# Layer two's expert tiles handled in twos

## The chip, the cores and the metric

The kernel runs on one core of a Trainium2 chip. The metric is the device time of one execution in microseconds (us). Before the change the median of three runs is 450.36 us (449.4 to 452.46).

## The reference

The model has two layers on 1024 tokens of 256 numbers. Each layer is `x + s * silu(ffn(xn))`, with `xn` the normalised rows and `s` an attention of them: causal softmax attention in layer one, a linear attention with elu, a layernorm and a gate in layer two. The change is in the feed-forward part of layer two, a mixture of 32 experts, 4 chosen by each token, beside a shared part:

```
g = jnp.einsum('th,ehi->eti', x, w_gate)      # h = 256, i = 96
u = jnp.einsum('th,ehi->eti', x, w_up)
hmid = jax.nn.silu(g) * u
routed = jnp.einsum('eti,te,eih->th', hmid, combine, w_down)
return (shared + routed).reshape(b, s, h)
```

Everything is computed in fp32.

## The kernel before, in words

**Layout.** The kernel routes the tokens: each of the 4096 pairs of token and expert gets a slot, the slots are sorted by expert and cut in tiles of 128 rows. In layer two an expert begins on a half tile, so a tile has 64 rows of one expert and 64 of another; there are 48 such tiles (`NT1`).

**One tile of layer two** goes through these steps. GpSimd gathers its 128 rows of 256 numbers from DRAM by an indirect DMA (`gather`, L524) into one of four buffers `xg`. TensorE transposes them (`turn`, L1034, two transposes), ScalarE copies the result out of PSUM (L699). TensorE multiplies by gate and up weights (`up`, L1052 for the first 64 rows, L1054 for the other 64, products of 64 columns of the array that run side by side). ScalarE takes the Silu (L711), VectorE the product (L1539). TensorE transposes the 96 hidden columns (`turn_h`, L1065), VectorE copies them out (L1562). TensorE multiplies by the down weights (`down`, L1087 and L1089, again in halves of 64 columns). ScalarE weighs the rows (`weigh`, L720), SyncE stores them (L442). The second half's weights are copied by VectorE into small buffers ahead of the products (L1550 gate and up, L1556 down).

**Order.** Each engine runs its own program in order; semaphores tie them. `run_steps` (L342) writes that order out: a stage is (lag, every, work), and in step u an engine runs, in the order of its list, each stage on item u - lag where that is a multiple of `every`. On TensorE the list of layer two is turn(t), up(t - 1), turn_h(t - 2), down(t - 3), one tile a step (L1131). GpSimd's loop of gathers is not in `run_steps`: gather(t) waits until tile t - 4 has been turned.

**Rows that ride along.** The same stage prepares the attention of layer two, eight blocks of rows: VectorE adds three biases to block i (`row_bias`, L1572), ScalarE takes its Silu (`row_silu`, L747, the instruction at L750) and raises `s_e`, and GpSimd multiplies it by gains and shifts (`gate_row`, L565 and L567). The bias steps come at 6i, 6i + 1, 6i + 2, the Silu at tile step 6i + 3, last in ScalarE's list. GpSimd's part stands between two gathers:

```
for t in range(4, s.NT):
    gather(t)
    ...
    if s.n == 1 and t >= 8 and (t - 8) % 6 == 0:
        gate_row((t - 8) // 6)
...
def gate_row(i):
    ...
    po.wait_ge(s_e, i + 1)
```

After the stage TensorE goes on with the shared part (L1249), and GpSimd gathers the weighed rows back (L574). In layer one the tiles run through the same helper functions, with L1046 and L1083 as products.

Of the kernel before, what the change touches and what calls it, by code (L numbers as in the profile page):

```python
# [74 lines left out]
def build_program(nc, x, consts, wqkv0, wo0, wr0, rb0, gub0, dnb0, gu0, dn0,  # L75
# [4 lines left out]
    with ctx:  # L80
# [81 lines left out]
        gu_second = [bias_bf[:, :].bitcast(f32), til[:, 1536:1920]]  # L162
        dn_second = [wo0_sb[0:F1, n, :] for n in range(2)]
# [186 lines left out]
        def run_tiles(s, stages, rows=()):  # L350

            body = 8 if s.n else 4

            def slot4(work):
                return lambda t, j: work(t, t % 4)

            tile_stages = [(lag, every, slot4(work)) for lag, every, work in stages]
            run_steps(s.NT, body, tile_stages + (list(rows) if s.n else []))
# [266 lines left out]
        def _(ac):  # L625
# [67 lines left out]
            def tiles(s):  # L693
# [7 lines left out]

                def gate(t, j):
                    if s.n == 0:
                        ac.wait_ge(s.g_ready, t + 1)
                        ac.activation(sig[:, j % 2, 0:s.F], gbuf[:, j % 2, :], ACT.Sigmoid, scale=ALPHA)\  # L705
                          .then_inc(s.sig_ready, 1)
                    else:
                        ac.wait_ge(s.gu_done, t + 1)
                        if t >= 2:
                            ac.wait_ge(s.h_ready, t - 1)  # L710
                        ac.activation(sig[:, j % 2, 0:s.F], ps[:, 2 + j % 2, 0:s.F], ACT.Silu)\  # L711
                          .then_inc(s.sig_ready, 1)

                def weigh(t, j):
                    ac.wait_ge(s.y_done, t + 1)
# [4 lines left out]
                    ac.activation(ybuf[:, j, :], ps[:, 6 + j % 2, 0:D], ACT.Copy, scale=wtile[:, t:t + 1])\  # L720
# [133 lines left out]
        def _(pe):  # L854
# [159 lines left out]
            def tiles(s):  # L1014
# [13 lines left out]

                def turn(t, j):
# [7 lines left out]
                def up(t, j):  # L1037
                    if t >= 2:
                        pe.wait_ge(s.u_ready if s.n == 0 else s.h_ready, t - 1)
                    b0, w = 2 + j % 2, 2 * s.F  # L1040
                    pe.wait_ge(s.xgT_ready, t + 1)
                    if s.n == 0:
                        pe.wait_ge(s.w_full[j], (t + (4 - j)) * 4)
                        for m in range(4):
                            for k in range(KD):
                                mm = pe.matmul(ps[:, b0, m * P:(m + 1) * P], gw[:, j, k * w + m * P:k * w + (m + 1) * P],  # L1046
                                               xgT[:, j % 2, k, :], start=(k == 0), stop=(k == KD - 1))
                    else:
                        pe.wait_ge(s.gu_copied, t + 1)
                        e = pe.snap(now[j], min_val=0, max_val=s.E - 1)  # L1050
                        for k in range(KD):
                            pe.matmul(ps[0:HALF_ROWS, b0, 0:w], xgT[:, j % 2, k, 0:HALF_ROWS], gu[:, bass.ds(e * (KD * w) + k * w, w)],  # L1052
                                      start=(k == 0), stop=(k == KD - 1))
                            mm = pe.matmul(ps[HALF_ROWS:P, b0, 0:w], xgT[:, j % 2, k, HALF_ROWS:P], gu_second[j % 2][:, k * w:(k + 1) * w],  # L1054
                                           start=(k == 0), stop=(k == KD - 1))
                    mm.then_inc(s.gu_done, 1)

                def turn_h(t, j):
                    if t == 0:
                        pe.wait_ge(s.wide_read, NTT)  # L1060
                    pe.wait_ge(s.h_ready, t + 1)
                    if t >= 2:
                        pe.wait_ge(s.hT_ready, t - 1)
                    for k in range(s.KF):
                        mm = pe.transpose(ps[0:s.FP, 4 + j % 2, k * P:(k + 1) * P], ubuf[:, j % 2, k * s.FP:(k + 1) * s.FP], ident)  # L1065
                    mm.then_inc(s.hT_done, 1)

                def down(t, j):
                    if t == 0 and s.n == 0:
# [5 lines left out]
                    if t == 0 and s.n == 0:  # L1075
                        pe.wait_ge(s_dn0, 80)
                    pe.wait_ge(s.h_ready if s.n == 0 else s.hT_ready, t + 1)
                    if s.n == 1:
                        pe.wait_ge(s.dn_copied, t + 1)
                    e = pe.snap((now if j == 0 else before)[j], min_val=0, max_val=s.E - 1)  # L1080
                    if s.n == 0:
                        for k in range(s.KF):
                            mm = pe.matmul(ps[:, 6 + j % 2, 0:D], hT[0:s.FP, j % 2, k, :],  # L1083
                                           dn[0:s.FP, bass.ds(e * (s.KF * D) + k * D, D)],
                                           start=(k == 0), stop=(k == s.KF - 1))
                    else:
                        pe.matmul(ps[0:HALF_ROWS, 6 + j % 2, 0:D], hT[0:F1, j % 2, 0, 0:HALF_ROWS], dn[0:F1, bass.ds(e * D, D)],  # L1087
# [750 lines left out]
```

## Time and profile before

| | |
|---|---|
| median of 3 runs | 450.36 us (449.4 to 452.46) |
| the profiled execution, its own time | 447.87 us |
| its span, first to last instruction | 446.1 us |
| mean granted TensorE clock | 0.996 of full speed |
| TensorE matmuls busy | 428.8 us (96%) |
| VectorE, ScalarE, GpSimd busy | 339.2, 237.2, 227.9 us |
| first `turn` of layer two to the first shared product after the stage | 282.59 to 382.29 us |

The profile is one execution on the chip. PE is TensorE's matmuls, PEld its weight loads, DVE VectorE, ACT ScalarE, POOL GpSimd, SP SyncE. Times are us from the start of the span; matmuls are pipelined, so that their durations overlap and the distance between starts tells the pace. A wait is put down to the instruction that released it; "issue" is time in which the engine waited for nothing that the profile shows.

### The profile page before, as it was taken

The numbers are of one execution on the slowest core, as the hardware profiler recorded it, in microseconds if no ns is written. First come the engines' busy times: TensorE is split into PE (matmuls) and PEld (weight loads), VectorE is DVE, ScalarE is ACT, GpSimd is POOL, SyncE is SP. The second block draws the span as 40 slices with busy tenths as digits, with TensorE's granted clock in tenths as the row PEclk, the third lists the DMA queues.
The fourth block names the chain that finished last, engine by engine and source line by source line (L and its number), as shares of the span: only waits on it lengthen the run. The fifth ranks groups of instructions, "written<-read, shape, count | busy, mean of one in ns | idle before, by whom it ended". The sixth has DMA issues, their size and how long they took to land.

```text
span 446.1 us, 10373 instructions
## 1 busy us (share of the span) xinstructions
PE 428.8 (96%) x3213; PEld 311.8 (70%) x3213; DVE 339.2 (76%) x1191; ACT 237.2 (53%) x620; POOL 227.9 (51%) x224
## 2 busy tenths in 40 slices
PE   8999999999999999899999899999999999999996
PEld 4757899889999999567666685555454555466684
DVE  5886799988877666789999988776566566444896
ACT  3383233354433443999999636455555555723721
POOL 2123678777743330477875100776666663377720
PEclk9999999999999999899999999999999999999999
DMA  8947888889999994298779760334344443233322
GB/s 249 405 141 276 305 276 277 248 250 296 301 301 296 298 304 150 67 227 193 155 192 233 293 195 1 83 108 138 124 143 129 129 135 95 88 102 107 95 72 71
DMA packets 42276, 84.20 MB, mean 189 GB/s; under 512 B 7136, under 2 KB 27104, under 8 KB 41584
## 3 DMA queue, kind: packets, MB, share of 16 engines
q1 hardware_dynamic: 30656, 60.99, 41.7%
q0 software_dynamic: 9936, 20.85, 18.2%
q10 hardware_dynamic: 1632, 1.71, 1.2%
q8 instruction: 28, 0.46, 0.4%
q14 instruction: 24, 0.20, 0.1%
HBM read 65.81 MB, written 15.60 MB: 182 GB/s over the span
## 4 chain that ended last, share of the span: by engine, by line
PE 80%; DVE 14%; issue 2%; DMA 2%; SPq 1%; ACT 1%; POOL 0%; DVEq 0%
PE ps L1046 15%; PE ps L1052 8%; PE ps L1083 7%; PE ps L1249 6%; PE ps L1087 6%; PE ps L1034 5%; PE ps L1172 5%; PE ps L1147 3%; PE ps L902 3%; PE ps L1260 3%; PE ps L1065 3%; PE ps L905 2%; PE ps L886 2%; PE ps L1217 2%; DVE til L1601 2%
## 5 line engine op out<-in xcount | busy, mean ns | idle before, releaser
L524 POOL DMA_INDIRECT til<-xn_rows,gidx x95 | 95.2, 1002 | 112.4 <-PE ps L1034 68.3
L1046 PEld LDWEIGHTS ps<-til,experts 128*128 128x128 f32 x752 | 90.9, 192 | 6.1 <-DVE til L1525 3.3
L1046 PE MATMUL ps<-til,experts 128*128 128x128 f32 x752 | 91.9, 275 | 2.2 <-DVE til L1525 1.5
L699 ACT ACTIVATE til<-ps 128x256 f32<-128x256 f32 x95 | 36.4, 383 | 104.1 <-PE ps L1034 103.3
L773 ACT ACTIVATE til<-til,mxs 128x128 f32<-128x128 f32 (+1 forms) x128 | 49.0, 454 | 0.0
L1083 PE MATMUL ps<-experts,til 128*128 x188 | 48.4, 381 | 0.0
L720 ACT ACTIVATE til<-ps,wtile 128x256 f32<-128x256 f32 x95 | 44.5, 468 | 2.0 <-PE ps L1089 1.7
L1052 PE MATMUL ps<-experts,til 128*64 x192 | 41.4, 338 | 0.0
L1601 DVE CUSTOM_DVE_ANT_0 til<-ps,cst 128x128 f32<-128x128 f32 (+1 forms) x128 | 37.8, 352 | 4.4 <-PE ps L1147 3.7
L1034 PE MATMUL ps<-cst,til 128*128 128x128 f32 x190 | 38.8, 286 | 0.0
L1034 PEld LDWEIGHTS ps<-cst,til 128*128 128x128 f32 x190 | 21.9, 142 | 18.5 <-issue 18.5
L1083 PEld LDWEIGHTS ps<-experts,til 128*128 128x128 f32 x188 | 32.1, 190 | 2.8 <-issue 0.3
L1522 DVE TENSOR_SCALAR til<-ps,bcol 128x128 f32<-128x128 f32 x47 | 16.4, 348 | 21.6 <-PE ps L1046 21.5
L1172 PE MATMUL ps<-cst,til 128*128 128x128 f32 x192 | 28.8, 288 | 4.1 <-DVE til L1610 2.9
L587 POOL DMA_INDIRECT rou<-sorted_rows,slotu x16 | 20.2, 1261 | 22.7 <-DMA sorted_rows<-til 16.6
L1089 PE MATMUL ps<-wo,til 96*64 96x256 f32 x96 | 31.0, 405 | 0.0
L1087 PE MATMUL ps<-experts,til 96*64 x96 | 31.0, 404 | 0.0
L1172 PEld LDWEIGHTS ps<-cst,til 128*128 128x128 f32 x192 | 21.4, 145 | 13.2 <-issue 10.4
L1527 DVE SCALAR_TENSOR_TENSOR til<-til 128x256 f32<-128x256 f32 x47 | 28.4, 604 | 1.6
L1052 PEld LDWEIGHTS ps<-experts,til 128*64 128x64 f32 x192 | 22.4, 136 | 9.9 <-issue 7.9
L1533 DVE TENSOR_TENSOR til<-til 128x256 f32<-128x256 f32 x47 | 27.1, 576 | 2.6 <-ACT til L705 0.5
L705 ACT ACTIVATE til<-til 128x256 f32<-128x256 f32 x47 | 19.6, 418 | 17.4 <-DVE til L1523 17.3
(232 smaller groups left out, 926.1 us busy)
## 6 DMA issues: line engine op xcount, KB each, us to landing
experts<-in_gu SPq DMA_DIRECT2D x47, 512.0 KB, 5.4
sorted_rows<-til SPq DMA_DIRECT2D x95, 128.0 KB, 1.7
experts<-in_gu SPq DMA_DIRECT2D x8, 768.0 KB
experts<-in_dn SPq DMA_DIRECT2D x4, 1024.0 KB, 12.1
experts<-in_dn SPq DMA_DIRECT2D x8, 384.0 KB
til<-xn_rows,gidx POOLq DMA_INDIRECT x95, 3.1
experts<-att SPq DMA_DIRECT2D x44, 32.0 KB
xr<-in_x SPq DMA_DIRECT2D x2, 512.0 KB, 4.2
```

The costliest lines, as they stand in the source:

```text
L524: po.indirect_dma_start(xg[:, t % 4, :], None, xn_dram[s.n], bass.IndirectOffsetOnAxis(ap=gidx[:, t:t + 1], axis=0))\
L699: ac.activation(xgT[:, j % 2, :, :], ps[:, j % 2, 0:D].rearrange("p (k t) -> p k t", k=KD), ACT.Copy)\
L720: ac.activation(ybuf[:, j, :], ps[:, 6 + j % 2, 0:D], ACT.Copy, scale=wtile[:, t:t + 1])\
L773: ins = ac.activation(pr[h % len(pr)][:, cols], pr[h % len(pr)][:, cols], ACT.Exp, bias=mxs[:, h % len(pr), tt:tt + 1], scale=-1.0)
L1034: mm = pe.transpose(ps[:, j % 2, k * P:(k + 1) * P], xg[:, j, k * P:(k + 1) * P], ident)
L1046: mm = pe.matmul(ps[:, b0, m * P:(m + 1) * P], gw[:, j, k * w + m * P:k * w + (m + 1) * P], xgT[:, j % 2, k, :], start=(k == 0), stop=(k = ...
L1052: pe.matmul(ps[0:HALF_ROWS, b0, 0:w], xgT[:, j % 2, k, 0:HALF_ROWS], gu[:, bass.ds(e * (KD * w) + k * w, w)], start=(k == 0), stop=(k == K ...
L1083: mm = pe.matmul(ps[:, 6 + j % 2, 0:D], hT[0:s.FP, j % 2, k, :], dn[0:s.FP, bass.ds(e * (s.KF * D) + k * D, D)], start=(k == 0), stop=(k = ...
L1087: pe.matmul(ps[0:HALF_ROWS, 6 + j % 2, 0:D], hT[0:F1, j % 2, 0, 0:HALF_ROWS], dn[0:F1, bass.ds(e * D, D)], start=True, stop=True)
L1089: mm = pe.matmul(ps[HALF_ROWS:P, 6 + j % 2, 0:D], hT[0:F1, j % 2, 0, HALF_ROWS:P], dn_second[j % 2], start=True, stop=True)
L1172: mm = pe.transpose(ps[:, 4 + h % 2, n * P:(n + 1) * P], pr[h % len(pr)][:, n * P:(n + 1) * P], ident)
L1601: ve.tensor_tensor_reduce(out=pr[h % len(pr)][:, cols], in0=ps[:, h % 4, cols], in1=maskz[:, (1 - tt) * P:2 * P], scale=1.0, scalar=3.0e38 ...
```

## The change

Layer two's 48 tiles become 24 pairs. In each step TensorE turns both tiles of pair p (four transposes), turns the hidden columns of both tiles of pair p - 2 (two transposes), then runs the gate and up products of both tiles of pair p - 1 and the down products of both tiles of pair p - 2. ScalarE copies both turned tiles by one instruction, takes one Silu for both, and weighs the two tiles one after the other; VectorE forms one product for both, and copies both tiles' hidden columns by one instruction. The copies of the second half's weights stay one for a tile, with four buffers of each kind in place of two. `row_bias` and `row_silu` are called in steps of pairs, with `every` 3 in place of 6 and the same lags 0 to 3. The last four of the eight groups of weight placement come in one step. GpSimd's and SyncE's programs are not touched. Layer one keeps its order; its functions only lose the branches of layer two. The core of the diff:

```diff
-        gu_second = [bias_bf[:, :].bitcast(f32), til[:, 1536:1920]]
-        dn_second = [wo0_sb[0:F1, n, :] for n in range(2)]
+        xgT1 = til[:, 1024:2048].rearrange("p (s c k t) -> p s c k t", s=2, c=2, k=KD)
+        rows_h = til[:, 2048:2560].rearrange("p (s c n) -> p s c n", s=2, c=2)
+        sig1 = til[:, 2560:3072].rearrange("p (s c n) -> p s c n", s=2, c=2)
+        hT1 = til[0:F1, 3584:4096].rearrange("p (s c t) -> p s c t", s=2, c=2)
+        xn_free = xn[:, :, :].rearrange("p t n -> p (t n)")
+        gu_second = [xn_free[:, n * 384:(n + 1) * 384] for n in range(4)]
+        dn_second = [wo0_sb[0:F1, n, :] for n in range(2)] + [xn_free[0:F1, 1536 + n * D:1536 + (n + 1) * D] for n in range(2)]
...
-        def run_tiles(s, stages, rows=()):
-
-            body = 8 if s.n else 4
+        def run_tiles(s, stages):
 
             def slot4(work):
                 return lambda t, j: work(t, t % 4)
 
-            tile_stages = [(lag, every, slot4(work)) for lag, every, work in stages]
-            run_steps(s.NT, body, tile_stages + (list(rows) if s.n else []))
+            run_steps(s.NT, 4, [(lag, every, slot4(work)) for lag, every, work in stages])
+
+        def run_double_tiles(stages):
+
+            run_steps(NT1 // 2, NT1 // 2, stages)
...
+                def turn_two(p, j):
+                    ac.wait_ge(s.xgT_done, 2 * p + 2)
+                    if p >= 2:
+                        ac.wait_ge(s.gu_done, 2 * p - 2)
+                    ac.activation(xgT1[:, p % 2, :, :, :], ps[:, p % 2, :].rearrange("p (c k t) -> p c k t", c=2, k=KD), ACT.Copy)\
+                      .then_inc(s.xgT_ready, 1)
...
+                def gate_two(p, j):
+                    ac.wait_ge(s.gu_done, 2 * p + 2)
+                    if p >= 2:
+                        ac.wait_ge(s.h_ready, p - 1)
+                    ac.activation(sig1[:, p % 2, :, 0:F1], ps[:, 2 + p % 2, 0:4 * F1].rearrange("p (c n) -> p c n", c=2)[:, :, 0:F1], ACT.Silu)\
+                      .then_inc(s.sig_ready, 1)
+
+                def weigh_two(p, j):
+                    for t in (2 * p, 2 * p + 1):
+                        weigh(t, t % 4)
...
                 def weigh(t, j):
-                    ac.wait_ge(s.y_done, t + 1)
+                    ac.wait_ge(s.y_done, t + 1 if s.n == 0 else t // 2 * 2 + 2)
...
+                    y = ps[:, 6 + t % 2, 0:D] if s.n == 0 else ps[:, 6 + t // 2 % 2, t % 2 * D:(t % 2 + 1) * D]
+                    ac.activation(ybuf[:, j, :], y, ACT.Copy, scale=wtile[:, t:t + 1])\
                       .then_inc(s.y_ready, 1)
...
-                    run_tiles(s, [(0, 1, turn), (0, 1, last_wide), (4, 1, weigh), (1, 1, gate)], [(3, 6, row_silu)])
+                    run_double_tiles([(0, 1, turn_two), (0, 1, last_wide), (1, 1, gate_two), (2, 1, weigh_two), (3, 3, row_silu)])
...
+                def experts_of_four(g, j):
+
+                    pe.load((now, before)[g % 2], texi[0:1, g * 4:g * 4 + 4])
+
+                def expert(t):
+
+                    return pe.snap((now, before)[t // 4 % 2][t % 4], min_val=0, max_val=s.E - 1)
+
+                def turn_two(p, j):
+                    if p >= 2:
+                        pe.wait_ge(s.xgT_ready, p - 1)
+                    for c in range(2):
+                        t = 2 * p + c
+                        pe.wait_ge(s.xg_full[t % 4], (t // 4 + 1) * 16)
+                        for k in range(KD):
+                            mm = pe.transpose(ps[:, p % 2, c * D + k * P:c * D + (k + 1) * P], xg[:, t % 4, k * P:(k + 1) * P], ident)
+                        mm.then_inc(s.xgT_done, 1)
+
+                def up_two(p, j):
+                    if p >= 2:
+                        pe.wait_ge(s.h_ready, p - 1)
+                    pe.wait_ge(s.xgT_ready, p + 1)
+                    w = 2 * F1
+                    for c in range(2):
+                        t = 2 * p + c
+                        at = slice(c * w, (c + 1) * w)
+                        pe.wait_ge(s.gu_copied, t + 1)
+                        e = expert(t)
+                        for k in range(KD):
+                            pe.matmul(ps[0:HALF_ROWS, 2 + p % 2, at], xgT1[:, p % 2, c, k, 0:HALF_ROWS], gu[:, bass.ds(e * (KD * w) + k * w, w)],
+                                      start=(k == 0), stop=(k == KD - 1))
+                            mm = pe.matmul(ps[HALF_ROWS:P, 2 + p % 2, at], xgT1[:, p % 2, c, k, HALF_ROWS:P], gu_second[t % 4][:, k * w:(k + 1) * w],
+                                           start=(k == 0), stop=(k == KD - 1))
+                        mm.then_inc(s.gu_done, 1)
+
+                def turn_h_two(p, j):
+                    if p == 0:
+                        pe.wait_ge(s.wide_read, NTT)
+                    pe.wait_ge(s.h_ready, p + 1)
+                    if p >= 2:
+                        pe.wait_ge(s.hT_ready, p - 1)
+                    for c in range(2):
+                        mm = pe.transpose(ps[0:F1, 4 + p % 2, c * P:(c + 1) * P], rows_h[:, p % 2, c, 0:F1], ident)
+                    mm.then_inc(s.hT_done, 1)
+
+                def down_two(p, j):
+                    if p >= 2:
+                        pe.wait_ge(s.y_ready, 2 * p - 2)
+                    if p == 1:
+                        pe.wait_ge(s.lists, 3)
+                    pe.wait_ge(s.hT_ready, p + 1)
+                    for c in range(2):
+                        t = 2 * p + c
+                        at = slice(c * D, (c + 1) * D)
+                        pe.wait_ge(s.dn_copied, t + 1)
+                        e = expert(t)
+                        pe.matmul(ps[0:HALF_ROWS, 6 + p % 2, at], hT1[:, p % 2, c, 0:HALF_ROWS], dn[0:F1, bass.ds(e * D, D)],
+                                  start=True, stop=True)
+                        mm = pe.matmul(ps[HALF_ROWS:P, 6 + p % 2, at], hT1[:, p % 2, c, HALF_ROWS:P], dn_second[t % 4],
+                                       start=True, stop=True)
+                        mm.then_inc(s.y_done, 1)
...
                 def up(t, j):
                     if t >= 2:
...
-                def turn_h(t, j):
+                def down(t, j):
...
                 def weights(t, j):
-                    for i in (((0, 1, 2), (3, 4), (5, 6, 7), ()), ((0, 1, 2, 3), (4, 5), (6, 7), ()))[s.n][t] if t < 4 else ():
+                    for i in (((0, 1, 2), (3, 4), (5, 6, 7), ()), ((0, 1, 2, 3), (4, 5, 6, 7), (), ()))[s.n][t] if t < 4 else ():
                         place_weights(s, i)
...
                 else:
-                    run_tiles(s, [(0, 1, turn), (0, 1, begin), (1, 1, up), (1, 1, weights), (0, 4, experts), (2, 1, turn_h), (3, 1, down)])
+                    run_double_tiles([(0, 1, turn_two), (0, 1, begin), (2, 1, turn_h_two), (0, 2, experts_of_four), (1, 1, up_two), (1, 1, weights),
+                                      (2, 1, down_two)])
 
...
                 def work(t, j):
-                    for i in ((range(6), (6, 7), ()), (range(4), (4, 5), (6, 7)))[s.n][t] if t < 3 else ():
+                    for i in ((range(6), (6, 7), ()), (range(4), (4, 5, 6, 7), ()))[s.n][t] if t < 3 else ():
                         weight_columns(i)
-                    if t == 3:
+                    if t == (3, 2)[s.n]:
                         ve.wait_ge(s.rank_done, 3 + NTT)
                         link(ve.tensor_reduce(wtile[:, 0:NT], ps[:, 7, D:D + 3 * NT].rearrange("p (a t) -> p t a", a=3), AX.X, ALU.add))
...
+                def gate_two(p, j):
+                    ve.wait_ge(s.sig_ready, p + 1)
+                    if p >= 2:
+                        ve.wait_ge(s.hT_done, p - 1)
+                    ve.tensor_tensor(rows_h[:, p % 2, :, 0:F], sig1[:, p % 2, :, 0:F],
+                                     ps[:, 2 + p % 2, 0:4 * F].rearrange("p (c n) -> p c n", c=2)[:, :, F:2 * F], ALU.mult).then_inc(s.h_ready, 1)
+
+                def copy_gate_up(p, j):
+                    if p == 0:
                         ve.wait_ge(s_w1, 256)
                         ve.wait_ge(s.lists, 2)
-                    if t >= 2:
-                        ve.wait_ge(s.gu_done, t - 1)
-                    if j == 0:
-                        ve.load(second[t // 4 % 2], texi[0:1, HALF_ROWS + t:HALF_ROWS + t + 4])
-                    e = ve.snap(second[t // 4 % 2][j], min_val=0, max_val=s.E - 1)
-                    ve.tensor_copy(gu_second[t % 2], gu1_sb[:, bass.ds(e * (KD * 2 * F), KD * 2 * F)]).then_inc(s.gu_copied, 1)
-
...
+                def copy_down(p, j):
+                    for t in (2 * p, 2 * p + 1):
+                        if t >= 4:
+                            ve.wait_ge(s.y_done, t - 3)
+                        e = ve.snap(second[t // 4 % 2][t % 4], min_val=0, max_val=s.E - 1)
+                        ve.tensor_copy(dn_second[t % 4], dn1_sb[:, bass.ds(e * D, D)]).then_inc(s.dn_copied, 1)
+
+                def turned_two(p, j):
+                    ve.wait_ge(s.hT_done, p + 1)
+                    if p >= 2:
+                        ve.wait_ge(s.y_done, 2 * p - 2)
+                    ve.tensor_copy(hT1[:, p % 2, :, :], ps[0:F, 4 + p % 2, 0:2 * P].rearrange("p (c t) -> p c t", c=2)).then_inc(s.hT_ready, 1)
 
...
                 else:
-                    run_tiles(s, [(-1, 1, copy_gate_up), (2, 1, turned), (1, 1, gate), (1, 1, copy_down), (0, 1, weights(s))],
-                              [(0, 6, row_bias(0)), (1, 6, row_bias(1)), (2, 6, row_bias(2))])
+                    run_double_tiles([(0, 1, copy_gate_up), (0, 1, weights(s)), (2, 1, turned_two), (1, 1, gate_two), (1, 1, copy_down),
+                                      (0, 3, row_bias(0)), (1, 3, row_bias(1)), (2, 3, row_bias(2))])
 
 
             link(ve.memset(ones_e[:, :], 1.0))
```

## Rows read from the trace of the kernel before

**Rows 1.** The page, busy time by engine, and granted clock in 40 slices.
```profile
PE 428.8 (96%) x3213; PEld 311.8 (70%) x3213; DVE 339.2 (76%) x1191; ACT 237.2 (53%) x620; POOL 227.9 (51%) x224
...
PEclk9999999999999999899999999999999999999999
```

**Rows 2.** Windows: stretch, its length, busy us of each engine, clock, DMA share, GB/s.
```profile
340.00:350.00 10.00, 10.00 (x79) 5.05 (x77) 6.29 (x23) 4.99 (x16) 6.78 (x8) 1.00 0.41 128
```

**Rows 3.** Waits of 290 to 378 us: who waited for whom, total, times, longest.
```profile
ACT til L699 <- PE ps L1034: 37.2, 44, 0.9
POOL til L524 <- PE ps L1034: 25.9, 31, 1.1
```

**Rows 4.** Timeline of TensorE, one tile: start, duration, engine, line, operation.
```profile
345.28 0.44 PE L1034 MATMUL ps<-cst,til 128*128 128x128 f32 x2
345.65 0.38 PE L1052 MATMUL ps<-experts,til 128*64 x1
...
346.19 0.33 PE L1052 MATMUL ps<-experts,til 128*64 x1
...
346.45 0.31 PE L1065 MATMUL ps<-cst,til 128*96 128x128 f32 x1
346.70 0.43 PE L1087 MATMUL ps<-experts,til 96*64 x1
...
346.96 0.38 PE L1087 MATMUL ps<-experts,til 96*64 x1
...
347.28 0.44 PE L1034 MATMUL ps<-cst,til 128*128 128x128 f32 x2
```

**Rows 5.** Timeline of TensorE after the last `turn`: `down`, then `up`.
```profile
378.96 0.38 PE L1087 MATMUL ps<-experts,til 96*64 x1
...
379.18 0.33 PE L1052 MATMUL ps<-experts,til 128*64 x1
...
379.35 0.32 PE L1052 MATMUL ps<-experts,til 128*64 x1
```

**Rows 6.** Timeline of TensorE in layer one's attention: six transposes in a row.
```profile
189.31 0.85 PE L1172 MATMUL ps<-cst,til 128*128 128x128 f32 x6 [0.25 <-DVE experts L1610]
```

**Rows 7.** Timeline of GpSimd: gathers, and blocks of rows between and after them.
```profile
283.35 1.00 POOL L524 DMA_INDIRECT til<-xn_rows,gidx  x1 [0.30 <-issue]
...
292.95 0.74 POOL L565 TENSOR_TENSOR rou<-att,lnb 128x256 f32<-128x256 f32 x1
293.77 0.73 POOL L567 TENSOR_TENSOR att<-att,experts 128x256 f32<-128x256 f32 x1
294.66 0.98 POOL L524 DMA_INDIRECT til<-xn_rows,gidx  x1
...
375.42 0.73 POOL L565 TENSOR_TENSOR stk<-att,lnb 128x256 f32<-128x256 f32 x1 [4.44 <-ACT att L750]
```

**Rows 8.** The gathers of L524: issue to landing, all 95.
```profile
DMA to landing us min/median/max: 2.7/3.1/6.2
```

**Rows 9.** Groups of ScalarE, 284 to 384 us: count, busy, mean ns, idle before.
```profile
L750 ACT ACTIVATE att<-att 128x512 f32<-128x512 f32 x8 | 5.0, 623 | 0.6 <-DVE att L1572 0.6
L645 ACT ACTIVATE att<-ps 128x512 f32<-128x512 f32 x1 | 0.6, 597 | 1.1 <-PE ps L905 1.1
```

**Rows 10.** Timeline of ScalarE: a `weigh`, and what follows without a wait.
```profile
292.36 0.47 ACT L720 ACTIVATE til<-ps,wtile 128x256 f32<-128x256 f32 x1 [0.22 <-DVE wtile L1502]
292.73 0.24 ACT L711 ACTIVATE til<-ps 128x96 f32<-128x96 f32 x1
```

**Rows 11.** Timeline of TensorE: its idle time ahead of layer one's attention.
```profile
182.29 0.94 PE L1147 MATMUL ps<-experts 16*128 16x128 f32 x16 [1.41 <-DVE mxs L1601]
```

**Rows 12.** Windows behind it, columns as in Rows 2.
```profile
183.00:184.00 1.00, 1.00 (x11) 0.84 (x5) 0.78 (x7) 1.00 (x4) 0.00 (x0) 0.61 0.00 0
...
185.00:186.00 1.00, 0.97 (x5) 1.00 (x6) 1.00 (x9) 1.00 (x4) 0.69 (x2) 0.50 0.30 70
186.00:187.00 1.00, 1.00 (x15) 0.67 (x17) 0.50 (x1) 1.00 (x4) 0.70 (x2) 0.68 0.25 82
```

More of the change, by code:

```diff
@@ L1038, in up @@
                     if t >= 2:
-                        pe.wait_ge(s.u_ready if s.n == 0 else s.h_ready, t - 1)
+                        pe.wait_ge(s.u_ready, t - 1)
                     b0, w = 2 + j % 2, 2 * s.F
                     pe.wait_ge(s.xgT_ready, t + 1)
[L1042 to L1050, printed above, removed]
+                    pe.wait_ge(s.w_full[j], (t + (4 - j)) * 4)
+                    for m in range(4):
                         for k in range(KD):
[L1052 to L1055, printed above, removed]
+                            mm = pe.matmul(ps[:, b0, m * P:(m + 1) * P], gw[:, j, k * w + m * P:k * w + (m + 1) * P],
+                                           xgT[:, j % 2, k, :], start=(k == 0), stop=(k == KD - 1))
                     mm.then_inc(s.gu_done, 1)
-                def turn_h(t, j):
+                def down(t, j):
                     if t == 0:
[L1060 to L1069, printed above, removed]
                         pe.wait_ge(s.wide_read, NTT)
@@ L1074, in down @@
                         pe.wait_ge(s.lists, 3)
-                    if t == 0 and s.n == 0:
+                    if t == 0:
                         pe.wait_ge(s_dn0, 80)
-                    pe.wait_ge(s.h_ready if s.n == 0 else s.hT_ready, t + 1)
-                    if s.n == 1:
-                        pe.wait_ge(s.dn_copied, t + 1)
+                    pe.wait_ge(s.h_ready, t + 1)
                     e = pe.snap((now if j == 0 else before)[j], min_val=0, max_val=s.E - 1)
[L1081 to L1087, printed above, removed]
-                                  start=True, stop=True)
-                        mm = pe.matmul(ps[HALF_ROWS:P, 6 + j % 2, 0:D], hT[0:F1, j % 2, 0, HALF_ROWS:P], dn_second[j % 2],
-                                       start=True, stop=True)
+                    for k in range(s.KF):
+                        mm = pe.matmul(ps[:, 6 + j % 2, 0:D], hT[0:s.FP, j % 2, k, :],
+                                       dn[0:s.FP, bass.ds(e * (s.KF * D) + k * D, D)],
+                                       start=(k == 0), stop=(k == s.KF - 1))
                     mm.then_inc(s.y_done, 1)
@@ L1541, in copy_gate_up @@
-                def copy_gate_up(t, j):
-                    if t == 0:
+                    gu = ps[:, 2 + j % 2, :].rearrange("p (m t) -> p m t", m=4)
+                    g2, u2 = (a[:, j % 2, :].rearrange("p (m t) -> p m t", m=2) for a in (gbuf, ubuf))
+                    ve.tensor_scalar(g2[:, 0, :], gu[:, 0, :], bcol[:, 0, t:t + 1], LIMIT, ALU.add, ALU.min)
+                    ve.tensor_scalar(g2[:, 1, :], gu[:, 1, :], bcol[:, 1, t:t + 1], LIMIT, ALU.add, ALU.min).then_inc(s.g_ready, 1)
@@ L1552, in copy_down @@
[L1552 to L1563 removed]
+                        ve.wait_ge(s.xT_done, NTT)
```

65 lines of the change are left out of this document (22 added, 43 removed).

## The prediction

> **What bounds the kernel now.** I read the page first: TensorE's matmuls are busy for 428.8 of 446.1 us, no other engine for more than 339.2, and the clock is granted in full in nearly every slice [rows 1]. The windows of the expert stage of layer two say the same from close by: in ten microseconds TensorE is busy for all ten, VectorE for 6.3, ScalarE for 5.0, GpSimd for 6.8 [rows 2]. The waits then show who is early: ScalarE and GpSimd wait for TensorE's `turn`, 44 and 31 times, and no wait of TensorE for them is among the long ones [rows 3]. So the stage goes by TensorE's own order, 2.00 us a tile from `turn` to `turn` [rows 4], 4.00 us for two.
>
> **What the grouping saves.** Inside the 2.00 us the starts lie closer where the kind of product stays. Products of 64 columns follow each other at 0.17 us in `up`, and even from `down` to `up` it is 0.22 us when no transpose comes between [rows 5]. Where the whole array takes over, the same steps are 0.26 (`up` to `turn_h`) and 0.32 us (`down` to `turn`), and from a whole-array transpose to the first product of 64 columns 0.25 us pass [rows 4], though transposes alone follow at (0.85 - 0.31) / 5 = 0.11 us [rows 4, 6]. Two tiles now have four such excursions to the whole array and back, the change leaves one. A pair step of the new order, added up: six transposes 5 x 0.11 + 0.25 = 0.80; eight starts of `up`, 0.54 to the fourth and 5 x 0.17 up to the first `down`, 1.39; four of `down`, 3 x 0.22 + 0.32 = 0.98. That is 3.17, say 3.2 us against 4.00: 0.8 us saved a pair. Ends: 0.5 (the array needs more of the drain than I read) and 0.9 (transposes hidden still better).
>
> **The fewer instructions of ScalarE and VectorE** are worth nothing by themselves: both have room. By rows 2 a pair costs VectorE 2.5, ScalarE 2.0 and GpSimd 2.7 us before the merging, all under 3.2. The one new short path is `up_two` to Silu to product to `turn_h_two`: TensorE has 0.98 of `down` and some 0.45 of four transposes before it needs the result, 1.4 us. A weigh of 256 columns takes 0.47 us [rows 10] and bounds the Silu of 192; the same for the product and two hand-overs at 0.08, as between the two GpSimd steps [rows 7], make 1.1 us. It is covered, with 0.3 us a step as the upper end should VectorE come late from its copies. `down_two` has the whole of `up_two` (1.39 us) to cover one copy of at most 0.60 us. The copies of the second half's weights keep their number and have two more buffers; they and their waits lie in VectorE's slack. Filling and draining the deeper steps I take as nought, between -2 (fewer switches there) and +3 us (the last pair has nothing to cover its copies).
>
> **What the change moves: the Silu of the rows that ride along.** `row_silu(i)` stood at tile step 6i + 3. It now stands at pair step 3i + 3, which is tiles 6i + 6 and 6i + 7, and there last, behind `weigh_two`. GpSimd's program is not changed: `gather(8 + 6i)`, then `gate_row(i)`, which waits for that Silu, then `gather(9 + 6i)`. Behind the waiting instruction is thus the gather of the odd tile of pair 4 + 3i, which TensorE turns first thing in step 4 + 3i. Before, the Silu came ahead of the gather's turn; the trace has one case of such a wait, at the last block, where 4.44 us of it cost nothing because no gather was left [rows 7]. In the new order it happens at i = 0 to 6, seven times, with a gather behind.
>
> The chain, from the moment E when TensorE ends pair step 3i + 3 (E is when the next start would come, 0.32 after the last `down`):
> - the last `down` ends 0.06 after E (0.38 long, rows 4), hand-over 0.08;
> - two weighs at 0.37 from start to start [rows 10], 0.74;
> - `row_silu`, 0.62 [rows 9], hand-over 0.08;
> - `gate_row`, from its start to the next gather's, 294.66 - 292.95 = 1.71 [rows 7];
> - that gather from issue to landing, 3.1 by the median, 2.7 at the least, taken up to 4.0 [rows 8], hand-over 0.08.
>
> Together 6.47 us after E the odd tile can be turned; it would have been turned 0.22 after E. TensorE stands still for 6.25 us (5.8 to 7.2). The following pairs are not late: their gathers issue at 1.30 us each [rows 7], and TensorE needs 3.2 us for a pair. Seven times 6.25 is 43.8 us.
>
> **The clock.** The one long idle time of TensorE in this trace, 1.41 us [rows 11], was followed by a clock of half speed: 0.61 in the next window but one, 0.50, and 0.68 before it was full again [rows 12], some 3.4 us at 1.2 GHz. An idle time of 6.25 us is more than four times as long, so I expect the same after each of the seven: 3.4 us at half speed give back half of themselves, 1.7 us, together 11.9. The ends are 0 (the low clock falls into the idle time) and two such stretches, 24 us. The Trainium skill, page "TensorE: Matmul & The Clock Gate", section "HAM oscillation — how this bites in real kernels", tells of this very pattern, bursts of matmuls with a wait for a DMA between them, each of which starts cold; by it the term stands, and without it the sum would be 12 us lower.
>
> **The sum.** Pair steps 4 to 24 are 21: 21 x -0.8 = -16.8. Stalls +43.8. Clock +11.9. Together +38.9, on the profiled execution's own 447.87 us: 486.8. The median shown is 2.5 us above that execution, so I say 489 us. Nothing behind the stage changes: 63.8 us from the shared products to the end stay.
>
> **Rivals.**
> 1. *The gather is never late* (faster). If `gate_row` were released before step 3i + 3 ends, or gathers ran ahead of it, TensorE would keep its 3.2 us, and GpSimd with 2 x 1.30 + 1.71 / 3 = 3.2 us would just keep pace. Time: 450.4 - 16.8 = 434 us. For it: GpSimd's waits for TensorE today [rows 3]. Against: each step of the chain is in the program's order, not in a race. It decides from the point where the odd tile lands within 0.2 us of E. Chance 0.07.
> 2. *The stall and the gain cancel*: it takes stalls of 16.8 / 7 = 2.4 us with no loss of clock, less than the 2.7 us of the quickest gather alone. Chance 0.03, within 1% of 450.
> 3. *The switches are not what costs*: the drains stay, a pair takes 4.00 us, only the stall is new: 489 + 17 = 506 us. Against it speaks row 379.18, `up` straight after `down` [rows 5]. Chance 0.07.
> 4. *The clock never comes back inside the stage*: between stalls lie only three pair steps, 9.6 us; all of them at half speed would add 7 x 9.6 = 67 in place of 11.9: 544 us. Against: it came back after 3.4 us once work was steady [rows 12]. Chance 0.05.
>
> The forecast has 0.78. The range goes from 470 (landing 2.7, no loss of clock, 0.88 saved a pair, a quicker fill: 450.4 - 18.5 - 2 + 41) to 512 (landing 4.0 adds 6, a saving of 0.5 adds 6, the clock 12), and holds rival 3. A measurement of this kernel tells about 1% from no change. Faster 0.07, same 0.03, slower 0.90.
>
> **What would show it.** In the profile after: TensorE idle seven times for about 6 us in front of the third transpose of a step, released by a DMA; GpSimd waiting some 6 us for the Silu seven times, each in front of L565's counterpart; the two GpSimd products followed at once by a gather; clock digits of 5 to 8 in the slices of the stage; pair steps without a stall of 3.2 us; ScalarE with 24 copies of 512 columns. I am wrong if TensorE's idle time in the stage is under 20 us, or if the time is below 465 us.

## The result: 487.95 us, 8.4% slower

The changed kernel takes 487.95 us by the median of 10 runs (485.66 to 488.72), the kernel before 450.15 us (10 runs); the ratio is 1.084, 95% interval 1.082 to 1.087. 489 was forecast, in 470 to 512. The profiled execution has a span of 486.6 us against 446.1. Its page shows TensorE busy for no longer than before (427.3 against 428.8 us, [rows 1]), only with holes in the second half, and a granted clock that leaves the full level there:

```profile
span 486.6 us, 10073 instructions
...
PE 427.3 (88%) x3213; PEld 326.6 (67%) x3213; DVE 326.5 (67%) x1143; ACT 230.0 (47%) x572; POOL 225.3 (46%) x224
...
PE   8999999999999998999988996756955865999996
...
PEclk9899999999999997999999999779778877999999
```

The waits of the changed kernel from 290 to 415 us (who waited for whom: total, times, longest) name it. `turn_two` is L1062 here, GpSimd's rows L571 and L573, the rows' Silu L768:

```profile
PEld ps L1062 <- DMA til<-xn_rows,gidx: 40.9, 7, 5.9
PE ps L1062 <- DMA til<-xn_rows,gidx: 39.3, 7, 5.7
...
POOL rou L571 <- ACT att L768: 26.5, 4, 8.2
POOL stk L571 <- ACT att L768: 17.9, 3, 6.1
```

Seven waits of TensorE for a gather, seven waits of GpSimd for the Silu; of before, GpSimd's only such wait is the one at 375.42 [rows 7]. One of the seven in the timeline (start, duration, engine, line, operation, idle before):

```profile
318.24 0.44 PE L1062 MATMUL ps<-cst,til 128*128 128x128 f32 x2
318.36 0.84 ACT L738 ACTIVATE til<-ps,wtile 128x256 f32<-128x256 f32 x2 [0.54 <-PE ps L1105]
...
319.09 0.63 ACT L768 ACTIVATE att<-att 128x512 f32<-128x512 f32 x1
319.79 0.72 POOL L571 TENSOR_TENSOR rou<-att,lnb 128x256 f32<-128x256 f32 x1 [6.14 <-ACT att L768]
320.59 0.72 POOL L573 TENSOR_TENSOR att<-att,experts 128x256 f32<-128x256 f32 x1
321.46 0.98 POOL L530 DMA_INDIRECT til<-xn_rows,gidx  x1
...
324.29 0.69 PE L1062 MATMUL ps<-cst,til 128*128 128x128 f32 x2 [5.61 <-DMA til<-xn_rows,gidx]
...
329.26 0.66 PE L1062 MATMUL ps<-cst,til 128*128 128x128 f32 x4
...
332.38 0.66 PE L1062 MATMUL ps<-cst,til 128*128 128x128 f32 x4
```

That is the chain of the prediction: the first tile's turn starts at 318.24, then come two weighs, the Silu, two products of GpSimd and the gather, and the second tile's turn starts 6.05 us after the first. From there to the next step 4.97 us pass, and only the one after that has the pair step of 3.12 us. The windows in between (columns as in [rows 2]) say why the 4.97 is long. The granted clock falls to 0.50 of full speed, 1.2 GHz, in the idle time and comes back inside the window of 328:

```profile
320.00:321.00 1.00, 0.00 (x0) 0.00 (x0) 0.00 (x0) 0.00 (x0) 0.92 (x2) 1.00 0.48 159
321.00:322.00 1.00, 0.00 (x0) 0.00 (x0) 0.00 (x0) 0.00 (x0) 0.85 (x2) 0.91 0.00 0
322.00:323.00 1.00, 0.00 (x0) 0.00 (x0) 0.00 (x0) 0.00 (x0) 0.69 (x2) 0.50 0.00 0
...
326.00:327.00 1.00, 1.00 (x10) 0.72 (x8) 0.00 (x0) 0.00 (x0) 0.70 (x2) 0.50 0.31 86
...
328.00:329.00 1.00, 1.00 (x10) 0.56 (x6) 0.43 (x2) 0.33 (x1) 0.00 (x0) 0.67 0.35 123
329.00:330.00 1.00, 1.00 (x10) 0.62 (x6) 1.00 (x5) 0.62 (x2) 0.03 (x1) 1.00 0.05 8
```

The stage from its first turn to the first shared product went from 99.7 to 137.6 us (285.18 to 422.8). The tail kept its 63.8 us.

### The profile page after: what moved, and what is told of

It is laid out like the page before. It is cut to its first block, busy times and chain, and to the rows that moved or that the text cites. A ratio compares the mean times of both kernels' runs of the same rounds, so it can differ in the third digit from the quotient of the medians.

```text
span 486.6 us, 10073 instructions
## 1 busy us (share of the span) xinstructions
PE 427.3 (88%) x3213; PEld 326.6 (67%) x3213; DVE 326.5 (67%) x1143; ACT 230.0 (47%) x572; POOL 225.3 (46%) x224
## 4 chain that ended last, share of the span: by engine, by line
PE 73%; DVE 11%; DMA 7%; issue 3%; POOL 3%; ACT 2%; SPq 1%; DVEq 0%; ACTq 0%; POOLq 0%
PE ps L1125 13%; PE ps L1076 9%; PE ps L1141 6%; PE ps L1303 6%; PE ps L1226 5%; PE ps L1103 5%; DMA til<-xn_rows,gidx 5%; PE ps L1201 3%; PE ps L1062 3%; PE ps L904 3%; PE ps L920 3%; PE ps L1314 3%; DMA experts<-in_gu 2%; PE ps L1114 2%; PE ps L1271 1%
## 5 line engine op out<-in xcount | busy, mean ns | idle before, releaser
L1062 PE MATMUL ps<-cst,til 128*128 128x128 f32 x96 | 19.3, 312 | 39.9 <-DMA til<-xn_rows,gidx 39.9
L738 ACT ACTIVATE til<-ps,wtile 128x256 f32<-128x256 f32 x95 | 42.2, 470 | 17.1 <-PE ps L1105 17.1
L705 ACT ACTIVATE til<-ps 128x256 f32<-128x256 f32 x47 | 18.0, 383 | 65.6 <-PE ps L1114 65.6
L1076 PE MATMUL ps<-experts,til 128*64 x192 | 45.5, 391 | 0.2 <-ACT til L712 0.2
L1078 PE MATMUL ps<-xn,til 128*64 128x192 f32 x192 | 45.5, 391 | 0.0
L1062 PEld LDWEIGHTS ps<-cst,til 128*128 128x128 f32 x96 | 10.6, 150 | 51.4 <-DMA til<-xn_rows,gidx 42.8
L1659 DVE CUSTOM_DVE_ANT_0 til<-ps,cst 128x128 f32<-128x128 f32 (+1 forms) x128 | 37.9, 353 | 5.2 <-PE ps L1201 4.4
L1621 DVE COPY til<-ps 96x256 f32<-96x256 f32 x24 | 10.0, 417 | 42.4 <-PE ps L1089 42.4
L1076 PEld LDWEIGHTS ps<-experts,til 128*64 128x64 f32 x192 | 28.9, 162 | 11.3 <-issue 5.9
L1593 DVE TENSOR_TENSOR til<-til,ps 128x192 f32<-128x192 f32 x24 | 8.5, 353 | 37.7 <-ACT til L724 37.7
L712 ACT ACTIVATE til<-ps 128x512 f32<-128x512 f32 x24 | 14.3, 597 | 39.3 <-PE ps L1062 39.3
L1226 PE MATMUL ps<-cst,til 128*128 128x128 f32 x192 | 28.9, 289 | 4.5 <-DVE til L1668 3.5
L1575 DVE TENSOR_SCALAR til<-ps,bcol 128x128 f32<-128x128 f32 x47 | 16.3, 348 | 22.1 <-PE ps L1125 22.0
L1226 PEld LDWEIGHTS ps<-cst,til 128*128 128x128 f32 x192 | 21.5, 146 | 13.9 <-issue 9.6
L593 POOL DMA_INDIRECT rou<-sorted_rows,slotu x16 | 20.2, 1262 | 22.7 <-DMA sorted_rows<-til 17.0
## 6 DMA issues: line engine op xcount, KB each, us to landing
experts<-in_dn SPq DMA_DIRECT2D x4, 1024.0 KB, 11.9
```

Of the source, the lines that this page charges most:

```text
L738: ac.activation(ybuf[:, j, :], y, ACT.Copy, scale=wtile[:, t:t + 1])\
L1062: mm = pe.transpose(ps[:, p % 2, c * D + k * P:c * D + (k + 1) * P], xg[:, t % 4, k * P:(k + 1) * P], ident)
L1076: pe.matmul(ps[0:HALF_ROWS, 2 + p % 2, at], xgT1[:, p % 2, c, k, 0:HALF_ROWS], gu[:, bass.ds(e * (KD * w) + k * w, w)], start=(k == 0), st ...
L1078: mm = pe.matmul(ps[HALF_ROWS:P, 2 + p % 2, at], xgT1[:, p % 2, c, k, HALF_ROWS:P], gu_second[t % 4][:, k * w:(k + 1) * w], start=(k == 0) ...
L1226: mm = pe.transpose(ps[:, 4 + h % 2, n * P:(n + 1) * P], pr[h % len(pr)][:, n * P:(n + 1) * P], ident)
L1659: ve.tensor_tensor_reduce(out=pr[h % len(pr)][:, cols], in0=ps[:, h % 4, cols], in1=maskz[:, (1 - tt) * P:2 * P], scale=1.0, scalar=3.0e38 ...
```

## The experiments

Theory A is the prediction's: a gather stands behind GpSimd's rows, these wait for a Silu that now comes too late, and the clock falls in the wait. Theory B: gathers asked for in twos are too much for four buffers, wherever the rows stand. The switch between whole-array and 64-column work is a question of its own. Each kernel was timed in 4 executions, beside the kernel before, whose median was 450.3 to 450.6 us.

**E1, the rows after the pair.**

```diff
-                    if s.n == 1 and t >= 8 and (t - 8) % 6 == 0:
-                        gate_row((t - 8) // 6)
+                    if s.n == 1 and t >= 13 and (t - 13) % 6 == 0:
+                        gate_row((t - 13) // 6)
...
             gather_tiles(L[1])
+            gate_row(NTT - 2)
             gate_row(NTT - 1)
```

> The changed kernel with GpSimd's work on a block of rows moved from behind gather 8 + 6i to behind gather 13 + 6i, so that no gather of the next step stands behind it. Theory A (the odd tile's gather waits behind the rows, and nothing else in the grouping is slow): the seven idle times of 5.7 us (39.9 us in all) and the clock lost behind them (about 2.1 us each, 14.6) go, 488 - 54 = 434 us. Theory B (four buffers are too few for gathers that are asked for in twos, the rows only happen to stand there): stalls stay in front of the third transpose, some move, the time stays over 465 us.

441.85 us (439.38 to 443.06), ratio 0.981 (0.978 to 0.984). The seven stalls are gone and theory B with them; 46 us came back from moving one call. Six short waits for gathers are left, 2.1 us at the longest and 4.9 us in all. But 434 was expected. With the stall gone the next bound shows, in a window and in GpSimd's timeline of E1:

```profile
300.00:320.00 20.00, 19.20 (x180) 13.17 (x178) 13.37 (x41) 11.00 (x26) 16.32 (x15) 1.00 0.50 152
```

```profile
300.49 1.36 POOL L530 DMA_INDIRECT til<-xn_rows,gidx  x1 [0.92 <-PE ps L1063]
302.15 0.96 POOL L530 DMA_INDIRECT til<-xn_rows,gidx  x1 [0.30 <-issue]
303.13 1.65 POOL L571 TENSOR_TENSOR rou<-att,lnb 128x256 f32<-128x256 f32 x1
304.86 0.73 POOL L573 TENSOR_TENSOR att<-att,experts 128x256 f32<-128x256 f32 x1
305.73 0.99 POOL L530 DMA_INDIRECT til<-xn_rows,gidx  x1
```

Waits of E1 from 283 to 385 us:

```profile
POOL til L530 <- PE ps L1063: 6.8, 10, 2.9
...
PEld ps L1063 <- DMA til<-xn_rows,gidx: 4.9, 6, 2.1
```

GpSimd is busy for 16.3 of 20 us, and most gathers have 0.3 us behind them in which nothing starts: there is little room. The first product took 1.65 us here against 0.74 in [rows 7], while VectorE's weight copies ran. The Trainium skill, page "GPSIMD Engine Reference", section "2. Architecture", says that GpSimd's SBUF port is shared with VectorE; the longer product beside the copies agrees, though no run here takes the copies away. The 20 steps from the fourth to the last pair took 3.46 us on the mean, and in them TensorE waits for gathers and GpSimd for turned tiles.

**E2, the Silu early.**

```diff
-(1, 3, row_bias(1)), (2, 3, row_bias(2))])
+(1, 3, row_bias(1)), (1, 3, row_bias(2))])
...
-run_double_tiles([(0, 1, turn_two), (0, 1, last_wide), (1, 1, gate_two), (2, 1, weigh_two), (3, 3, row_silu)])
+run_double_tiles([(0, 1, turn_two), (0, 1, last_wide), (2, 3, row_silu), (1, 1, gate_two), (2, 1, weigh_two)])
```

> The changed kernel with the cause taken away at the other end: GpSimd's program as it is, but the third bias one pair step earlier and the rows' Silu at pair step 3i + 2, right behind the copy of the turned tiles. Theory A: the Silu is done when gather 8 + 6i has been issued or little later; no idle time over 1 us is left, 433 to 437 us, within 0.5% of the kernel with the rows moved. Theory B: over 465 us, as gathers and their order are the same as in the changed kernel.

440.32 us (439.35 to 441.94), ratio 0.976 (0.974 to 0.979). Taken away at the other end, with GpSimd's program as in the changed kernel, the stall goes too, and the time is that of E1 within the noise, 3 us above the range expected. TensorE's waits for gathers are 1.3 us at the longest. The first product took 0.72 to 0.75 us in all eight blocks, and yet the steps from the fourth to the last pair took 3.48 us on the mean. So a pace like E1's does not need E1's long products.

**E3, the Silu ahead of the weighs.**

```diff
-(1, 1, gate_two), (2, 1, weigh_two), (3, 3, row_silu)])
+(1, 1, gate_two), (3, 3, row_silu), (2, 1, weigh_two)])
```

> The changed kernel with one step of the chain shortened: the rows' Silu in the same pair step as now, but ahead of the two weighs instead of behind them. Theory A with my chain: the Silu no longer waits for the last down product (about 0.9 us) and for two weighs (0.74 us); each idle time falls from 5.7 to about 4.3 us, 7 x 1.4 = 10 us, the clock still falls each time: 478 us. If the gather's own landing alone set the end (rival), 488 us.

489.27 us (487.5 to 493.93): nothing gained, as the rival has it. Yet the trace shows a shorter wait. TensorE's turns in E3:

```profile
322.94 0.69 PE L1062 MATMUL ps<-cst,til 128*128 128x128 f32 x2 [4.67 <-DMA til<-xn_rows,gidx]
...
328.44 0.66 PE L1062 MATMUL ps<-cst,til 128*128 128x128 f32 x4
331.56 0.66 PE L1062 MATMUL ps<-cst,til 128*128 128x128 f32 x4
```

The idle time fell by 0.94 us (expected 1.4; the products took 0.79 and 1.05, as they now ran beside VectorE's copies), and the step behind grew from 4.97 to 5.50 us. The clock fell in the window of 321 and came back in that of 328, as in the changed kernel: TensorE began earlier, and did more of its work at half speed. From stall to stall it is 16.85 us against 17.29, but of that only 0.9 us is left at the end of the stage (136.7 against 137.6 us), less than the spread of the total. E9 puts this to the test.

**E4, the wait filled.**

```diff
                     for c in range(2):
...
+                        if c == 1 and p >= 4 and (p - 4) % 3 == 0:
+                            for _ in range(44):
+                                pe.matmul(ps[:, 4 + p % 2, D:2 * D], ones_bf[:, :], ones_bf[:, :].unsqueeze(1).broadcast_to([P, 2, P]), start=True, stop=True)
                         pe.wait_ge(s.xg_full[t % 4], (t // 4 + 1) * 16)
```

> The changed kernel with 44 matmuls of ones (128x128 by 256 columns, bf16, into a free half bank that nobody reads) put in each of the seven idle times; the wait for the gather stays. Theory A with a clock term: the fillers take 4.7 to 5.2 us of the 5.7 idle ones, the granted clock stays at 2.4 GHz, and the 2.1 us that each following step lost come back, 7 x 2.1 = 14.6: 473 us. Rival (the slower step behind a stall has another cause, such as the burst of gathers at that time): 488 us.

474.8 us (471.75 to 475.51), ratio 1.051 (1.047 to 1.055). TensorE in E4, one stall, and a window just behind it:

```profile
301.23 0.44 PE L1065 MATMUL ps<-cst,til 128*128 128x128 f32 x2
301.50 4.97 PE L1062 MATMUL ps<-ones_bf 128*128 128x256 bf16 x44
307.29 0.44 PE L1065 MATMUL ps<-cst,til 128*128 128x128 f32 x2 [0.81 <-DMA til<-xn_rows,gidx]
...
310.33 0.66 PE L1065 MATMUL ps<-cst,til 128*128 128x128 f32 x4
```

```profile
308.00:309.00 1.00, 0.98 (x12) 0.92 (x14) 0.40 (x1) 0.36 (x1) 0.69 (x2) 1.00 0.28 74
```

The gather is as late as before, 6.06 us after the first tile; the clock stays full, and the step behind takes 3.04 us in place of 4.97. The fillers are all that E4 adds, and the total falls by 13.2 us: that much of the loss is the clock's.

**E5, the rows behind the last gather.**

```diff
-                    if s.n == 1 and t >= 8 and (t - 8) % 6 == 0:
-                        gate_row((t - 8) // 6)
...
             gather_tiles(L[1])
-            gate_row(NTT - 1)
+            for i in range(NTT):
+                gate_row(i)
```

> The changed kernel with all eight of GpSimd's blocks of rows moved behind the last gather. E1 took 442 us where I expected 434: its pair steps are 3.46 us on the mean and not 3.12, with GpSimd busy for 16.3 of 20 us and 0.3 idle between gathers. Theory A' (with the stall gone GpSimd's own work is the bound: two gathers and a third of a block, whose products take up to 1.65 us while VectorE copies): without the blocks the steps go down to TensorE's 3.12 us, 20 x 0.34 = 7 us less, 434 to 435 us; the blocks hide behind the wait for the last stored tiles. Rival (four buffers and the gathers' landing set the 3.46): 441 us as E1.

436.05 us (435.49 to 436.44), ratio 0.969 (0.965 to 0.974): 5.8 us less than E1. GpSimd's work on the rows held E1 up: with it moved, with the same four buffers and the same gathers, 18 of the 20 steps are at 3.12 us. This kernel beats both.

**E6, two excursions to the whole array.**

```diff
-run_double_tiles([(0, 1, turn_two), (0, 1, begin), (2, 1, turn_h_two), (0, 2, experts_of_four), (1, 1, up_two), (1, 1, weights),
-                  (2, 1, down_two)])
+run_double_tiles([(0, 1, turn_two), (0, 1, begin), (1, 2, experts_of_four), (1, 1, up_two), (1, 1, weights), (2, 1, turn_h_two),
+                  (3, 1, down_two)])
```

(with `weigh_two` at lag 3 and `copy_down` at lag 2, on top of E5)

> E5 with the hidden columns turned between the gate and up products and the down products, which then take the pair before (lag 3): the same instructions, but the array is switched to whole-array transposes and back twice a pair, not once. Theory of the switch (0.10 into the transposes, 0.13 out of them, 0.04 on the product after): 24 x 0.27 = 6.5 us and about 1 us for one step more of draining over E5. Rival (the pair step is short for another reason, fewer waits and instructions): equal to E5 within 1 us apart from the draining.

436.18 us (435.27 to 438.9): equal to E5. By the total the theory of the switch falls; by the steps it stands. Turns of E5, then of E6:

```profile
302.91 0.66 PE L1061 MATMUL ps<-cst,til 128*128 128x128 f32 x4
303.40 0.38 PE L1088 MATMUL ps<-cst,til 128*96 128x128 f32 x2
...
306.03 0.66 PE L1061 MATMUL ps<-cst,til 128*128 128x128 f32 x4
```

```profile
319.98 0.66 PE L1061 MATMUL ps<-cst,til 128*128 128x128 f32 x4
...
322.02 0.42 PE L1088 MATMUL ps<-cst,til 128*96 128x128 f32 x2
...
323.39 0.65 PE L1061 MATMUL ps<-cst,til 128*128 128x128 f32 x4
```

3.12 against 3.41 us: a second excursion costs 0.29 us, and 0.27 was worked out. Over the stage most of it is given back. From the fourth turn of a pair to the last, E5 takes 64.7 us (two steps are longer, 4.47 and 4.04) and E6 68.1; but from the first turn to the fourth E5 takes 12.5 us and E6 10.1. The third step is 6.03 us in E5 and 3.25 in E6, which runs the first `down_two` a step later. In E5 that `down_two` also waits 1.06 us for VectorE, which still works behind the placement of the weights:

```profile
295.65 0.42 PE L1102 MATMUL ps<-experts,til 96*64 x1 [1.06 <-DVE til L1620]
```

(the changed kernel has the same wait at 296.60). To the first shared product E5 takes 85.7 us and E6 87.0, so 1.3 us of the 7.5 expected are left, too little for the totals to show. I had counted neither the wait nor the later start.

**E7, before, with the turns side by side.**

```diff
-run_tiles(s, [(0, 1, turn), (0, 1, begin), (1, 1, up), (1, 1, weights), (0, 4, experts), (2, 1, turn_h), (3, 1, down)])
+run_tiles(s, [(0, 1, turn), (0, 1, begin), (2, 1, turn_h), (1, 1, up), (1, 1, weights), (0, 4, experts), (3, 1, down)])
```

> The kernel before with one thing changed: tile t - 2's hidden columns are turned right behind tile t's rows, so that each tile has one excursion to the whole array in place of two; nothing is merged, every tile by itself (two waits for finished reads of a buffer are added for the first two tiles). Theory of the switch: a tile takes 2.00 - 0.27 = 1.73 us, 48 x 0.27 = 13 us, 437 us. Rival (what the change saves comes from the merged copy, Silu and product): 450 us.

(The edit also adds two waits for finished reads of a buffer, for the first two tiles.) 459.63 us (459.33 to 459.85), ratio 1.022 (1.017 to 1.027): slower, where both theories had faster or equal. TensorE in E7:

```profile
320.36 0.44 PE L1034 MATMUL ps<-cst,til 128*128 128x128 f32 x2
...
321.30 0.31 PE L1065 MATMUL ps<-cst,til 128*96 128x128 f32 x1 [0.51 <-DVE til L1539]
...
323.08 0.44 PE L1034 MATMUL ps<-cst,til 128*128 128x128 f32 x2
323.40 0.31 PE L1065 MATMUL ps<-cst,til 128*96 128x128 f32 x1
...
324.88 0.33 PE L1034 MATMUL ps<-cst,til 128*128 128x128 f32 x1
```

A tile without a wait takes 1.80 us in place of 2.00: the excursion saved is worth 0.20. But `turn_h` now comes one `down` (0.58) and one `turn` (0.37, [rows 4]) behind the `up` whose Silu and product it needs, and its weight load waits for VectorE's product 37 times, 20.2 us. In the change that distance is four `down` products and four transposes. So the pairing has its own worth: in this order it gives the Silu and the product the time they need, where single tiles with the turns side by side have 0.95 us. Other orders of single tiles were not tried.

**E8, before, with the Silu late.**

```diff
-(4, 1, weigh), (1, 1, gate)], [(3, 6, row_silu)])
+(4, 1, weigh), (1, 1, gate)], [(7, 6, row_silu)])
```

> The kernel before with the rows' Silu four tile steps later (6i + 7 in place of 6i + 3), where the change puts it, and nothing else changed. Theory A: the stall comes without any pairing. Chain from the end of tile step 6i + 7: about 0.1 for the Silu's end, 1.7 for the two products, 2.9 for the gather, against 2.0 when tile 9 + 6i is due: about 2.7 us idle seven times, 19 us, and some loss of clock behind each: 469 to 480 us. Rival (only gathers asked for in twos can be late): 450 us.

501.78 us (499.8 to 503.78), ratio 1.116 (1.109 to 1.123). The stall comes without any pairing, and in the expected size; the time is 22 us above the range expected. TensorE in E8, and windows behind that stall:

```profile
357.38 0.44 PE L1034 MATMUL ps<-cst,til 128*128 128x128 f32 x2 [2.83 <-DMA til<-xn_rows,gidx]
...
360.38 0.69 PE L1034 MATMUL ps<-cst,til 128*128 128x128 f32 x2
```

```profile
357.00:358.00 1.00, 0.62 (x6) 0.43 (x8) 0.00 (x0) 0.14 (x1) 0.90 (x1) 1.00 0.42 106
...
362.00:363.00 1.00, 1.00 (x7) 0.30 (x5) 0.29 (x2) 0.25 (x1) 0.28 (x1) 0.50 0.29 93
...
374.00:375.00 1.00, 1.00 (x6) 0.29 (x2) 0.83 (x5) 0.00 (x0) 0.88 (x2) 0.50 0.00 0
```

TensorE is busy without a gap, and the clock stays at 1.2 GHz in every window from 359 to 375, until shortly before the next stall; tiles go on at 3.53 us, turn to turn. Behind the stall after it the clock is low from 379 to 395, behind others for 3 to 14 us, behind one (342) not at all, though all seven idle times are 2.1 to 2.9 us and the work behind them is the same.

**E9, E3 with the wait filled** (E3's edit and 34 of E4's fillers).

> E3 (rows' Silu ahead of the two weighs) with the fillers of E4 in the idle times, 34 of them. In E3 the idle time fell from 5.70 to 4.67 us, and yet the whole took no less; the step behind took 5.50 in place of 4.97 us, as the low clock began and ended almost as before. If that is so, with the clock kept up the shorter chain must show against E4: 474.8 - 7 x 1.0 = 468 us. If the shorter chain is worth nothing by itself: 475 us.

469.83 us (469.1 to 471.06), ratio 1.042 (1.039 to 1.045): 5.0 us under E4. The shorter chain is worth 0.7 us a stall once the clock is kept up. E3 hid it.

**E10, E8 with the wait filled.**

```diff
                 def turn(t, j):
+                    if s.n == 1 and t >= 9 and (t - 9) % 6 == 0:
+                        for _ in range(20):
+                            pe.matmul(ps[:, 4 + j % 2, D:2 * D], ones_bf[:, :], ones_bf[:, :].unsqueeze(1).broadcast_to([P, 2, P]), start=True, stop=True)
```

> E8 (kernel before, rows' Silu four tile steps later) with 20 fillers of 256 columns, 2.15 us, ahead of the seven late transposes. E8 had idle times of 2.8 us as worked out, but took 502 us, and its clock stood at half speed for tens of microseconds after some of them. If the clock is all that E8 lost beside the waits: 450.3 + 7 x 2.75 = 469.5 us and a full clock. If something else slows the steps behind a stall: well over 480 us.

470.23 us (469.35 to 471.12), ratio 1.043 (1.040 to 1.046), mean granted clock 0.993. The seven waits cost 19.6 us against the kernel before, and E8 takes 31.6 us more than E10: that is, in the main, what the low clock cost. Of it 2.3 us lie in layer one's attention in the profiled executions (75.2 against 72.9 us), which neither edit touches.

## Why the prediction was right, point by point

**The bound and the pair step.** 3.12 us measured, 3.17 worked out and 3.2 taken: the saving was 0.88 us a pair, -18.5 us for 21 steps in place of -16.8. It was there all along, under the stall; E5 shows it in the total.

**The chain.** 6.05 us from E to the odd tile, in place of 6.47. Hand-over 0.12, weighs 0.73, Silu with its hand-over 0.70, the two products 1.67, each within 0.04 us of its term. The gather's 2.83 from issue to TensorE's start is the one that was off: 3.18 was taken, from the median of all gathers in [rows 8]. The late one is issued in windows in which the DMA engines moved nothing (0 GB/s at 321 and 322), which may be why; that was not tested. Without a stall the odd tile is turned 0.27 us after the first, so TensorE stood for 6.05 - 0.27 = 5.8 us by the starts; over the seven it is 40.4, in place of 43.8. E1 and E2 show the cause from both ends, E8 makes it anew in the kernel before.

**The clock.** The term was 11.9 us, from the one event in the trace of before [rows 11, 12]. The steps behind the seven stalls took 4.8 to 5.2 us in place of 2.85, 14.3 in all; E4 gives 13.2. The size of the term was right partly by luck. The prediction let a low clock of 3.4 us fall wholly into work, 1.7 us a stall. It lasted 6.8 us each time (321.8 to 328.6 here), of which 2.1 to 2.9 us fell in the idle time; half of the rest is 2.0 to 2.4 us. The page of the Trainium skill cited in the prediction, "TensorE: Matmul & The Clock Gate", section "HAM oscillation — how this bites in real kernels", has each burst behind such a wait start cold. The trace agrees: each of the seven steps behind a wait starts at the low clock, and E4, with the wait filled, keeps the full one. Of the two ends of the term, 0 and 24 us, neither came true.

**The sum.** -18.5 + 40.4 + 14.3 is 36.2; the stage lost 37.9, and 1.7 is left for filling and draining, taken as nought. The errors of the terms (-1.7, -3.4, +2.4, +1.7) cancel to 1.0 us, which is luck. The profiled executions differ by 2.6 us more than the stage: layer one's attention took 72.9 us between its first score and its last turned probability, 71.3 before. In the profiled execution of before the clock was low for some 3.4 us there [rows 12], in that of the changed kernel for 6.8 us, from 185.3 to 192.1. E7, which has the attention of before, also had 6.8 us and took 73.1, so this is the luck of an execution and not the change. It goes far to explain why the profiled execution of before lay 2.3 us under its median of 450.15, a gap that the prediction added to its sum as 2.5.

**The rivals.** Rival 1 is E1, and its 434 us was wrong: 442. The step that failed is "GpSimd would just keep pace": a mean load of 3.2 us a pair against a step of 3.2 leaves no slack, and the steps came to 3.46 us. E5 shows that GpSimd's rows are the cause. Long products are not needed for it (E2). That the rows' 1.7 us fall into one pair of three, and four buffers do not even this out, fits the waits on both sides in E1, but was not tested by itself. The product's 0.74 us was also the shortest at hand: in the kernel before, the six blocks after the first took 0.90 to 0.92. Rival 3 falls by 3.12 us a pair. Rival 4 did not happen here, but in E8 the clock stayed low through nearly the whole stretch between two stalls, twice, so 0.05 was not too much for it. I had not seen that `down_two` of the first pair waits 1.06 us for VectorE.

## What to carry to other kernels

When a stage's unit doubles, list every piece of work that rides along on a lag, and follow each to whoever waits for it on an engine outside the list: here one Silu, four tile steps later, held up seven gathers and made the whole 38 us slower, and moving GpSimd's call repaid all of it and 14 us more (E5). Before a saving is booked, write down the next engine's load per step under the new pace, with its longest durations and not its shortest. A stall of TensorE is priced with the clock behind it, and a shorter stall need not show in the time: fill the wait in an experiment to see the chain by itself.

## What the runs showed of the hardware that I had not expected

How long the clock stays low behind an idle time cannot be read off one case. With pairs it was low for 6.8 us behind each of the seven stalls and back 4.0 to 4.8 us after TensorE resumed. With single tiles (E8), whose work switches the array four times as often per tile, it was low for 0 to 17 us behind seven stalls of 2.1 to 2.9 us, nearly all of it with TensorE's records without a gap. The work is not the only thing that differs, for the stalls of E8 are half as long, and behind the same idle time and the same work the clock differed as well. Layer one has the same idle time of 1.41 to 1.42 us in its attention in every profiled execution looked at here, and the attention's program is the same in all. Yet the clock was low for 3.4 us in before [rows 12] and in E6, 6.8 in the changed kernel, 10.2 in E4 and 13.7 in E8. A window of E8 there, columns as in [rows 2]:

```profile
184.00:197.00 13.00, 12.49 (x87) 8.20 (x89) 8.70 (x50) 9.78 (x28) 10.20 (x8) 0.50 0.55 136
```

The attention took 71.3, 71.2, 72.9, 73.8 and 75.2 us in these five. The prediction read its clock term from the one case of [rows 12], which was among the shortest. What decides the length was not taken apart and stays open.

A round trip between 64-column products and whole-array transposes costs 0.29 us (E6) and 0.20 us (E7), by the difference of steps without a wait.
